# Softmax denominators of the last attention layer: sums of four steps in place of two before TensorE adds them up

### What is the reference?

```python
NUM_HEADS = 8; HEAD_DIM = 32; SCALE = HEAD_DIM ** (-0.5)
tokens = x.reshape(B, C, N).transpose(0, 2, 1)            # N = 1024, C = 256
qkv = (tokens @ w_proj + b_proj).reshape(B, N, NUM_HEADS, 3 * HEAD_DIM)
q, k, v = jnp.split(qkv, 3, axis=-1)
attn = jnp.einsum('bihd,bjhd->bijh', q, k) * SCALE
attn = jax.nn.softmax(attn, axis=2)
res = jnp.einsum('bijh,bjhd->bihd', attn, v).reshape(B, N, NUM_HEADS * HEAD_DIM)
out = res @ w_out + b_out + tokens
```

### What does the change do?

Pairs are numbered k = 0 to 14. Pairs 2 to 13 are joined in twos into sums of four steps ("quads" 1 to 6), so that 9 sums and two single steps go through TensorE in place of 15 and two. The odd pair of a quad takes the even pair's sum with it: the sum is added to the first step's exponentials, and the second step's are added to that. In quads 1 to 4 POOL and VectorE add the carried sum for two heads each and POOL makes the pairs; in quads 5 and 6, and for pair 14, VectorE makes all sums alone. A quad's sum goes through TensorE at the step in which the second pair's sum went before. The waits of ScalarE on a buffer follow the new readers.

```diff
--- before.py
+++ after.py
@@ -57,6 +57,9 @@
 PV_BANK, DEN_BANK, MAX_BANK = 3, 4, 5
 MAX_BANKS = 3
 SUM_AT = 4
+QUADS = range(1, 7)
+QUAD_AT = 6
+ALONE_FROM = 5
 DIVIDE_AT = 3
 DIVIDE_PARTS = 4
 ROWS_AT = 4
@@ -198,7 +201,7 @@
         max3_made, max3_done, head_max_made, rows_made, rows_done = (sem(n) for n in ("max3_made", "max3_done", "head_max_made", "rows_made", "rows_done"))
         rows_placed = sems("rows_placed", BLK)
         ring3_full, ring3_free, pv3_made, pv3_copied = sem("ring3_full"), sem("ring3_free"), sem("pv3_made"), sem("pv3_copied")
-        sum3_done, sum3_used, den3_made = sem("sum3_done"), sem("sum3_used"), sem("den3_made")
+        sum3_pool, sum3_dve, sum3_used, den3_made = sem("sum3_pool"), sem("sum3_dve"), sem("sum3_used"), sem("den3_made")
         inverted, heads_div, proj_made, out_done, stored = (sem(n) for n in ("inverted", "heads_div", "proj_made", "out_done", "stored"))
 
         def tile(t):
@@ -309,9 +312,47 @@
         def rows_copied(n):
             return (ring3_free, ring("rows", n, 0)[0] + 1) if n else (rows_done, 1)
 
-        def sum_pairs(s):
-
-            return range((s - SUM_AT) // 2, (s - SUM_AT) // 2 + 1) if s >= SUM_AT and s % 2 == 0 else range(0)
+        SUMS = []
+        for _k in range(STEPS3 // 2 - 1):
+            if _k // 2 not in QUADS:
+                SUMS.append((2 * _k + SUM_AT, _k))
+            elif _k % 2:
+                SUMS.append((4 * (_k // 2) + QUAD_AT, _k))
+
+        def sums_at(s):
+
+            return [g for g, (at, _) in enumerate(SUMS) if at == s]
+
+        def sums_through(n):
+
+            return sum(k < (n + 1) * NT // 2 for _, k in SUMS)
+
+        def sum_used(s):
+
+            return [k for _, k in SUMS].index(s // 2) + 1
+
+        def carried(k):
+
+            return k % 2 == 1 and k // 2 in QUADS
+
+        def alone(k):
+
+            return k // 2 >= ALONE_FROM
+
+        def pool_heads(k):
+
+            return HG // 2 if carried(k) and not alone(k) else 0
+
+        def pool_adds(k):
+
+            return sum(1 + (pool_heads(i) > 0) for i in range(k + 1) if not alone(i))
+
+        def dve_adds(k):
+
+            return sum(carried(i) + alone(i) for i in range(k + 1))
+
+        def pair_added(k):
+            return (sum3_dve, dve_adds(k)) if alone(k) else (sum3_pool, pool_adds(k))
 
         def stack(eng, n, of_group, done):
 
@@ -698,13 +739,15 @@
                     ins = mm(banks[D * hd:D * (hd + 1), DEN_BANK, :], ones[:, :], probs3[s % PB3][:, hd, :], start=first, stop=last)
                 return ins
 
-            def denominators(k):
-
-                n, at = k // (NT // 2), k % (NT // 2)
-                pe.wait_ge(sum3_done, k + 1)
-                if at == 0 and n:
+            def denominators(g):
+
+                k = SUMS[g][1]
+                n = k // (NT // 2)
+                first, last = g == 0 or SUMS[g - 1][1] // (NT // 2) < n, n < BLK - 1 and g + 1 == sums_through(n)
+                pe.wait_ge(*pair_added(k))
+                if first and n:
                     pe.wait_ge(inverted, (DIVIDE_PARTS - 1) * (n - 1) + 1)
-                ins = add_denominators(2 * k, at == 0, at == NT // 2 - 1)
+                ins = add_denominators(2 * k, first, last)
                 ins.then_inc(sum3_used, 1)
 
             def project(ch, t, groups):
@@ -751,8 +794,8 @@
                     row_max3(c)
                 if s:
                     weigh3(s - 1)
-                for k in sum_pairs(s):
-                    denominators(k)
+                for g in sums_at(s):
+                    denominators(g)
                 if jt == ROWS_AT and n + 1 < BLK:
                     turn_max3(n + 1)
                 if n == BLK - 1 and jt == PROJ_AT:
@@ -760,7 +803,7 @@
                         project(0, t, range(NG))
             for t in range(CT):
                 project(1, t, range(1))
-            denominators(STEPS3 // 2 - 2)
+            denominators(len(SUMS) - 1)
             add_denominators(STEPS3 - 2, False, False)
             pe.wait_ge(ring3_free, ring("score", STEPS3 - 1, HG - 1)[0] + 1)
             add_denominators(STEPS3 - 1, False, True).then_inc(den3_made, 1)
@@ -908,9 +951,13 @@
                     before = s - PB3
                     act.wait_ge(pv3_made, before + 1)
                     if before % 2:
-                        act.wait_ge(sum3_done, before // 2 + 1)
+                        act.wait_ge(*pair_added(before // 2))
+                    elif carried(before // 2 + 1):
+                        act.wait_ge(sum3_dve, dve_adds(before // 2) + 1)
+                        if pool_heads(before // 2 + 1):
+                            act.wait_ge(sum3_pool, pool_adds(before // 2) + 1)
                     else:
-                        act.wait_ge(sum3_used, before // 2 + 1)
+                        act.wait_ge(sum3_used, sum_used(before))
                 for hd in range(HG):
                     use, src = ring("score", s, hd)
                     act.wait_ge(ring3_full, use + 1)
@@ -997,20 +1044,29 @@
             for g in range(1, NG):
                 place_ones(g)
             def sum_pair(k):
+                pool.wait_ge(pv3_made, 2 * k + 1)
+                if pool_heads(k):
+                    pool.wait_ge(sum3_pool, pool_adds(k - 1))
+                    of_pool = slice(HG - pool_heads(k), HG)
+                    half, pair_sum = (probs3[s % PB3][:, of_pool, :].rearrange("p h n -> p (h n)") for s in (2 * k, 2 * k - 2))
+                    tt(half, half, pair_sum, ALU.add).then_inc(sum3_pool, 1)
+                    pool.wait_ge(sum3_pool, pool_adds(k) - 1)
+                if carried(k):
+                    pool.wait_ge(sum3_dve, dve_adds(k))
                 pool.wait_ge(ring3_free, ring("score", 2 * k + 1, HG - 1)[0] + 1)
-                pool.wait_ge(pv3_made, 2 * k + 1)
                 both, other = (probs3[s % PB3].rearrange("p h n -> p (h n)") for s in (2 * k, 2 * k + 1))
-                tt(both, both, other, ALU.add).then_inc(sum3_done, 1)
+                tt(both, both, other, ALU.add).then_inc(sum3_pool, 1)
 
             def divide_heads(n):
                 pool.wait_ge(inverted, (DIVIDE_PARTS - 1) * (n + 1))
                 pool.wait_ge(pv3_copied, n + 1)
                 tt(heads[:, n // NCH, chunk(n % NCH)], heads_raw, rden3[:, :], ALU.mult).then_inc(heads_div, 1)
 
-            for k in range(STEPS3 // 2 - 1):
+            for k in range(2 * ALONE_FROM):
                 sum_pair(k)
                 if k % (NT // 2) == 1 and k > 1:
                     divide_heads(k // (NT // 2) - 1)
+            divide_heads(BLK - 2)
 
 
         @block.vector
@@ -1236,7 +1292,7 @@
 
                 if part == 0:
                     if n < BLK - 1:
-                        dve.wait_ge(sum3_used, (n + 1) * (NT // 2))
+                        dve.wait_ge(sum3_used, sums_through(n))
                     else:
                         dve.wait_ge(den3_made, 1)
                     if n:
@@ -1259,6 +1315,24 @@
                 dve.wait_ge(proj_made, ch * CT + t + 1)
                 stt(out=xa[:, t, chunk(ch)], in0=proj_bank(t), scalar=out_b[:, t:t + 1], in1=xa[:, t, chunk(ch)],
                     op0=ALU.add, op1=ALU.add).then_inc(out_done, 1)
+
+            def carry_pair(q):
+
+                k = 2 * q + 1
+                dve.wait_ge(*pair_added(k - 1))
+                dve.wait_ge(pv3_made, 2 * k + 1)
+                of_dve = slice(0, HG - pool_heads(k))
+                half, pair_sum = (probs3[s % PB3][:, of_dve, :].rearrange("p h n -> p (h n)") for s in (2 * k, 2 * k - 2))
+                tt(half, half, pair_sum, ALU.add).then_inc(sum3_dve, 1)
+                if alone(k):
+                    dve.wait_ge(sum3_dve, dve_adds(k) - 1)
+
+            def sum_pair(k):
+
+                dve.wait_ge(pv3_made, 2 * k + 1)
+                dve.wait_ge(ring3_free, ring("score", 2 * k + 1, HG - 1)[0] + 1)
+                both, other = (probs3[s % PB3].rearrange("p h n -> p (h n)") for s in (2 * k, 2 * k + 1))
+                tt(both, both, other, ALU.add).then_inc(sum3_dve, 1)
 
             first_maxima(0, 0)
             finish(2, 1, 0)
@@ -1277,6 +1351,11 @@
             for s in range(STEPS3):
                 n, jt = s // NT, s % NT
                 maxima = list(maxima_by(s))
+                if s % 4 == 0 and s // 4 - 1 in QUADS:
+                    carry_pair(s // 4 - 1)
+                for k in range(STEPS3 // 2 - 1):
+                    if alone(k) and s == 2 * k + 2:
+                        sum_pair(k)
                 for c in maxima[0:2]:
                     row_max3(c)
                 if n and 0 <= jt - DIVIDE_AT < DIVIDE_PARTS - 1:
```

### What did one profiled run look like?

One profiled execution on the slowest core, in us unless ns is written; L12 is line 12 of the kernel. 1 busy time (PEld: TensorE's weight loads), 2 busy tenths in 40 slices (PEclk: granted clock), 3 DMA queues, 4 the chain that ended last, 5 costly groups with the idle time before them and its releaser, 6 DMA issues.

```text
span 361.8 us, 4756 instructions; the slowest of 8 cores (354.5 to 361.8 us)
## 1 busy us (share of the span) xinstructions
PE 340.7 (94%) x1853; PEld 236.9 (65%) x1853; DVE 218.5 (60%) x354; ACT 167.6 (46%) x301; POOL 157.1 (43%) x92
## 2 busy tenths in 40 slices
PE   8699999999999999999799988779999999999993
PEld 6488887888888878878599756634445454433431
DVE  2465679644856895546966286678877777701014
ACT  1052465320534662424864215455456566678720
POOL 1020555400005564002892515465556775789920
PEclk9699999999899999999999999999999999999999
DMA  6660000000000000000000044558100000000011
GB/s 133 207 192 0 1 2 0 3 0 0 2 0 0 2 1 3 0 0 2 0 2 0 15 103 96 137 132 198 24 2 0 2 1 0 2 1 3 0 60 58
DMA packets 6439, 12.49 MB, mean 35 GB/s; under 512 B 1584, under 2 KB 1776, under 8 KB 6416
## 3 DMA queue, kind: packets, MB, share of 16 engines
q1 hardware_dynamic: 5936, 11.64, 12.3%
q0 software_dynamic: 192, 0.39, 0.5%
q10 hardware_dynamic: 288, 0.15, 0.3%
HBM read 4.80 MB, written 1.05 MB: 16 GB/s over the span
## 4 chain that ended last, share of the span: by engine, by line
PE 76%; DVE 17%; DMA 3%; ACT 2%; issue 1%; SPq 0%; ACTq 0%; DVEq 0%
PE banks L374 32%; PE banks L680 9%; PE banks L691 9%; PE banks L652 5%; PE banks L507 5%; PE banks L698 4%; DVE half_max L1232 4%; DVE half_max L1220 4%; DMA xa<-in_x 3%; PE banks L454 3%; DVE full_max L1125 2%; PE banks L718 2%; DVE row_max L1123 2%; DVE turned L1131 1%; PE banks L632 1%
## 5 line engine op out<-in xcount | busy, mean ns | idle before, releaser
L1220 DVE TENSOR_REDUCE half_max<-banks 128x1 f32<-128x512 f32 x96 | 59.4, 681 | 19.8 <-PE banks L652 19.8
L374 PE MATMUL banks<-turned,v_hi 128*128 128x512 f32 (+1 forms) x224 | 62.4, 365 | 0.0
L959 POOL TENSOR_TENSOR rden<-den,neg_one 128x1 f32<-128x1 f32 x24 | 13.0, 542 | 84.2 <-ACT probs L817 84.1
L680 PE MATMUL banks<-turned 97*128 97x512 f32 x128 | 48.4, 422 | 0.3 <-ACT h L917 0.3
L961 POOL TENSOR_TENSOR probs<-probs,rden 128x1024 f32<-128x1024 f32 x24 | 45.5, 1896 | 1.9
L374 PEld LDWEIGHTS banks<-turned,v_hi 128*128 128x128 f32 x224 | 39.2, 189 | 6.4 <-issue 0.7
L652 PE MATMUL banks<-turned 96*128 96x512 f32 x96 | 39.7, 418 | 2.6 <-ACT probs3b L896 1.4
L680 PEld LDWEIGHTS banks<-turned 97*128 97x128 f32 x128 | 23.2, 188 | 27.9 <-issue 11.7
L374 PE MATMUL banks<-turned,v_lo 128*128 128x512 f32 (+1 forms) x112 | 40.2, 359 | 0.0
L817 ACT ACTIVATE probs<-banks,bias 128x1024 f32<-128x1024 f32 x24 | 26.8, 1117 | 28.0 <-DVE bias L1126 25.2
L1131 DVE TENSOR_TENSOR turned<-banks,turned 128x512 fp32r<-128x512 f32 x48 | 30.8, 684 | 13.1 <-ACT turned L823 13.1
(11 more groups left out here) (167 smaller groups left out, 646.3 us busy)
## 6 DMA issues: line engine op xcount, KB each, us to landing
raw<-in_w SPq DMA_DIRECT2D x4, 512.0 KB, 9.3
turned<-u_lo SPq DMA_DIRECT2D x24, 64.0 KB, 2.0
turned<-v_lo SPq DMA_DIRECT2D x12, 128.0 KB, 2.3
turned<-v_hi SPq DMA_DIRECT2D x12, 128.0 KB, 2.3
turned<-u_hi SPq DMA_DIRECT2D x18, 64.0 KB, 2.0
xa<-in_x SPq DMA_DIRECT2D x2, 512.0 KB, 7.7
out<-xa SPq DMA_DIRECT2D x4, 256.0 KB, 2.5
raw<-in_w SPq DMA_DIRECT2D x1, 768.0 KB, 10.7
```

The source lines that it names most:

```text
L374: ins = mm(dst, lhs[i], rhs[j], start=first and n == 0, stop=last and n == 2)
L680: mm(dst, stacks[g][1][0:ST + 1, jt // TCH, hd, tile(jt % TCH)], stacks[g][0][0:ST + 1, ch, hd, :], start=True, stop=True).then_inc(ring3_ ...
L1220: nc.vector.tensor_reduce(half_max[:, n % 2, m // NCH, m % NCH:m % NCH + 1], max_bank(c), AX_X, ALU.max).then_inc(max3_done, 1)
```

### How long did it take before?

| what | us |
|---|---|
| median of 3 runs | 364.26 (363.28 to 365.84) |
| profiled execution, own time | 363.59 |
| its span, slowest core | 361.8 (cores 354.5 to 361.8) |
| PE busy | 340.7 (94%) |
| DVE busy | 218.5 (60%) |
| ACT busy | 167.6 (46%) |
| POOL busy | 157.1 (43%) |

### Faster or slower?

The edit cost 4.3% of the run time.

The changed kernel takes 380.81 us, median of 4 runs (378.29 to 381.43), where the kernel before takes 364.26 us, or 365.05 us with a fourth run: slower by 4.3%, ratio 1.0432 (to the 365.05), 95% interval 1.0388 to 1.0475. That fourth run took 390.67 us, as any kernel on these 8 cores sometimes runs in a slower state; without it the changed kernel is 4.5% slower. The forecast was 361.1 us, with a range up to 364.4.

A forecast was written before the change was run, and what follows sets the result against it. TensorE was taken to bound the last layer. 364.26 us less 5.2 saved plus 2.2 given back made 361.3 us, set to 361.1 because some of what is given back may overlap; range 358.7 to 364.4.

The forecast's parts named there:

- TensorE bounds the stage: Last layer, late stretches: TensorE busy 10.00 us of 10, other engines below it, so work leaving TensorE should shorten the span.
- a denominator set is worth 0.87 us: Steps with and without a denominator set on TensorE: each removed set saves 0.87 us, six save 5.2 us.
- ScalarE's copy of the heads: Last steps: four exponentials take 2.07 us of a 2.11 us step, so the 0.6 us copy no longer fits; 0.4 us lost.
- VectorE's half add takes 1.2 us and holds TensorE 0.4 us a time, 1.2 us in all: Ahead of the maxima of steps 8, 12 and 16: maxima pushed back 0.6 us, TensorE held about 0.4 us each time.
- The delay of the maxima behind a step's first score: Kernel before: VectorE was said to start a step's four maxima (2.48 us) 0.4 us after their step began.
- both engines slow each other: VectorE's and POOL's adds together: POOL's 11.5 us per four steps grows a quarter to 14.4, giving 366 us; slower given 0.13.
- POOL comes late for the sum of steps 16 to 19, 0.6 us: Sum used at step 22: POOL needs 6.9 us in a row, two short steps leave 6.3 us; 0.6 us lost.
- VectorE's late sums are free of POOL: Last steps: VectorE's two sums of 2.3 us each were said to run free of POOL.

### Why was the prediction wrong?

**The main cause.** VectorE's and POOL's half adds of one carried sum fall together and can't run side by side. VectorE's add, 1.22 us when alone, took 3.44 us in two of three quads (2.71 in the other), the rest of POOL's 2.38 us add and then its own. It stands in front of maxima, so TensorE stood 2.40 us for one of the three PSUM banks that VectorE's maxima empty, in each of three quads, and after 21 of the 24 such gaps on the eight cores its clock fell from 2.4 to 1.2 GHz for 3 to 10 us (on the slowest core after all three, 10 us each). With a single wait added, by which POOL's half add begins after VectorE's, the kernel went from 380.81 to 364.36 us, and the clock stayed at full speed. All of the 4.3% hangs on that overlap.

**How the loss adds up.** On the slowest core the mean clock from 255 to 345 us is 0.83. That is 0.17 x 90 x 2 = 31 us at half speed, about 15 us lost. Three gaps of 2.4 us are 7.2, and three saved denominator sets give back 2.6 by the forecast's price of 0.87 us: 19.9 us by this sum, and the steps 8 to 20 lasted 19.0 us longer. So the clock costs about twice what the waits do. Another core of the same run shows it by itself: it has three gaps of 2.40 us as well, but its clock held after the first, was halved for some 3 us after the second and for 10 us after the third, 0.92 in the mean (14 us at half speed), and its span is 366.6 us against 376.5, 2.5 us of which it was ahead already at the first gap. The slowest core of the kernel before, this core, and the slowest core of the changed kernel, in the same window:

```profile
255.00:345.00 90.00, 89.52 (x526) 40.43 (x522) 47.55 (x81) 59.69 (x117) 67.05 (x17) 1.00 0.00 1
...
255.00:345.00 90.00, 81.35 (x415) 36.66 (x414) 70.36 (x81) 53.65 (x105) 50.54 (x14) 0.92 0.00 1
...
255.00:345.00 90.00, 81.37 (x377) 37.15 (x376) 64.44 (x81) 46.15 (x89) 52.19 (x15) 0.83 0.00 1
```

TensorE is busy 81.4 us of 90 in both cores of the changed kernel; the slowest got 377 matmuls done in it, the other 415, and the kernel before 526 at a clock of 1.00.

**That TensorE bounds the stage, and that a denominator set is worth 0.87 us: right in the late steps.** With the last two quads alone the kernel took 362.89 us, 0.44% under the kernel before, for two sets; the last three steps were 0.87 us shorter by the trace, and the four before them 0.63. Those four hold ScalarE's copy of the heads, for which the forecast took off 0.4 us, and 0.24 are missing; that the copy is the cause was not tried by itself. In the steps with maxima the 0.87 us is not shown by any run: with POOL's half add delayed, steps 8 to 12 gained 0.39 us beside a gap of 0.19.

**That VectorE's half add takes 1.2 us and holds TensorE 0.4 us a time, 1.2 us in all: this is the step that failed.** It took 3.44 us and held TensorE 2.40 us a time, 7.2 in all, and the half clock that followed, about 15 us on the slowest core, had no term in the sum. The 1.2 us was right for an add by itself (1.22 us), and a gap of some tenths followed where POOL's add was made to wait: 0.19, 0.89 and 0.63 us, 1.7 us in all. (The delay of the maxima behind a step's first score was put at 0.4 us; the trace of the kernel before shows 0.77, from 303.61 to 304.38. It changes little.) The estimate came from VectorE's maxima, which read PSUM and had run beside POOL's sums in the trace before at 0.62 us each. The new add has both inputs in SBUF. The duration and the place of the add were costed, what ran beside it wasn't, though the diff released both engines by the same semaphore count. And the trace of the kernel before shows such a meeting in an earlier layer. There VectorE adds a single column, with both inputs in SBUF. By itself it took 0.16 us; beside a multiply of POOL it took 1.54 us and ended with it, at 111.79 and 111.78 us:

```profile
107.53 0.16 DVE L1125 TENSOR_TENSOR full_max<-row_max,t_row 128x1 f32<-128x1 f32 x1
...
109.88 1.90 POOL L961 TENSOR_TENSOR probs<-probs,rden 128x1024 f32<-128x1024 f32 x1
...
110.25 1.54 DVE L1125 TENSOR_TENSOR full_max<-row_max,t_row 128x1 f32<-128x1 f32 x1
```

**That both engines slow each other was named as the way to slower, at 366 us: the mechanism nearly right, the size wrong.** It was thought of as POOL's adds growing by a quarter. They didn't grow: POOL's half add took 2.38 us beside VectorE's and 2.36 alone. The one that came second waited for the rest of the first, and POOL's next sum then stood 1.22 us for VectorE's. It was also looked for where POOL's sums are awaited, and it hurt most where VectorE's maxima are. And a gap was priced as its own length; here one of 2.4 us cost about 7.5 us on the slowest core, (7.2 + 15.3) / 3.

**The rule behind it.** In the Trainium skill, "SBUF — State Buffer", section "Who interferes with whom", says that a VectorE instruction with two inputs in SBUF contends with a POOL instruction that reads SBUF, and that the second to issue blocks until the first has finished. The traces agree: 3.44 us against 1.22 for 1024 columns, and in the kernel before a small add of 256 columns, put beside POOL's 4.58 us sum, took 3.14 us and ended 0.29 us after that sum. The same section exempts reductions, and in the kernel before VectorE's maxima did take 2.48 us for four, with POOL busy beside them (at 272.30 us) and with POOL idle (at 276.21 us).

**That POOL comes late for the sum of steps 16 to 19, 0.6 us: right, and a little short.** In the changed kernel TensorE stood 1.05 us for that sum; POOL's work for it lasted 8.2 us and not 6.9, as it had to wait for VectorE's half add in between. With POOL's half add put behind VectorE's, TensorE stood 0.89 us, ScalarE stood 1.57 us for a buffer that POOL's late add still read, and steps 20 to 24 took 12.45 us against 10.98 in the kernel before. That kernel ties with the one before (ratio 1.0001; steps 8 to 31 last 71.32 us against 71.43) and doesn't reach the forecast 361.1. Its gaps of TensorE, 0.19, 0.89, 0.63 and 0.89 us, are 2.6 of the 5.2 us that six sets were to save; the rest is not accounted for one by one.

**That VectorE's late sums are free of POOL: not the first.** It starts beside POOL's last sum and takes 4.59 us in place of 2.29. It held nothing up that the trace shows, as VectorE was idle for 1.23 us behind it.

**That the amount of VectorE's work decides: ruled out.** With VectorE adding all four heads, 2.29 us a time and never beside POOL, the kernel took 367.74 us, 13 us less than with half of that work beside POOL.

**What stays open.** Whether the clock falls after a gap, and for how long, was not settled: after gaps of 2.4 us it was low for anything between nothing and ten us on different cores. With VectorE adding all four heads there were gaps of 1.26, 1.98 and again 1.26 us on the slowest core, and the first two halved the clock and the last didn't.

### What carries over to other kernels?

When a sum is divided between VectorE and POOL, look at what releases the two. If both add from SBUF and start together, expect them to run one after the other as here, and let the one with the critical work behind it go first. The trace before the change can show it: look for an operation of VectorE that has one size and very different durations. Order the two with a wait, or let one do the whole. Price a gap of the bounding TensorE by its length and by the half-clock time that may follow, and try the part of such a change that is free of both (here the last two quads) by itself.

### What did the runs show of the hardware?

- An add of VectorE from SBUF to SBUF and one of POOL ran one after the other, to within 0.2 us: 2.38 and 1.22 us by themselves, 3.44 together. It goes both ways. POOL's multiply of 128x512, 1.28 us by itself, took 3.25 us where it started 0.16 us after a VectorE add of 2.25 us:

```profile
356.11 2.25 DVE L1335 TENSOR_TENSOR probs3a<-probs3a,probs3b 128x2048 f32<-128x2048 f32 x1
356.27 3.25 POOL L1063 TENSOR_TENSOR raw<-probs,rden 128x512 f32<-128x512 f32 x1 [15.28 <-DVE rden L1306]
```

- The granted clock fell from 1.00 to 0.50 after most gaps of 2.4 us in a TensorE that had been busy without pause; TensorE then worked at half speed for 3 to 10 us before it rose. Counted over the eight cores of the profiled executions: after 21 of 24 gaps of 2.4 us, after 8 of 8 of some 1.97 us, after 4 of 16 of some 1.25 us, and after 1 of 64 of 0.6 to 1.1 us. "TensorE: Matmul & The Clock Gate" in the Trainium skill, Part 1, describes the low clock as the default that activity releases; the order of events in these windows agrees with it: TensorE stood still, the clock was low, and it rose again after TensorE had worked.
